# Sums over features and heads in the first sublayer by identity matmuls on TensorE

**Profile.** One profiled execution on the slowest core, in us unless ns is written; L12 is line 12 of the kernel. 1 busy time (PEld: TensorE's weight loads), 2 busy tenths in 40 slices (PEclk: granted clock), 3 DMA queues, 4 the chain that ended last, 5 costly groups with the idle time before them and its releaser, 6 DMA issues.

```text
span 973.4 us, 13492 instructions; the slowest of 8 cores (955.4 to 973.4 us)
## 1 busy us (share of the span) xinstructions
PE 764.3 (79%) x5020; PEld 511.1 (53%) x5020; DVE 589.8 (61%) x1439; ACT 398.0 (41%) x891; POOL 220.6 (23%) x280
## 2 busy tenths in 40 slices
PE   5000389998996769999998898789888987798987
PEld 3000365665565545665676555554564456456776
DVE  4999866454657877677237555654645347736653
ACT  1300035455465425664344453155413332564332
POOL 3445564123400415134000000000000120012121
PEclk8555688688798959998599999799986699799999
DMA  7940000000000000000010000110011001100000
GB/s 201 300 135 0 0 1 1 1 1 1 0 2 0 1 0 1 1 2 0 1 34 12 24 1 2 34 35 2 2 33 34 2 1 33 35 3 0 2 1 11
DMA packets 18769, 23.08 MB, mean 24 GB/s; under 512 B 4496, under 2 KB 15504, under 8 KB 18448
## 3 DMA queue, kind: packets, MB, share of 16 engines
q1 hardware_dynamic: 18704, 22.23, 7.8%
HBM read 15.47 MB, written 0.26 MB: 16 GB/s over the span
## 4 chain that ended last, share of the span: by engine, by line
PE 45%; DVE 33%; POOL 5%; ACT 5%; SPq 5%; issue 4%; DMA 2%; DVEq 1%; POOLq 0%; ACTq 0%
PE psum L1299 6%; PE psum L475 5%; SPq L955 4%; DVE maxima L1157 4%; PE psum L1371 2%; PE psum L502 2%; PE psum L483 2%; POOL rstd L430 2%; PE psum L1085 2%; PE psum L1060 2%; PE psum L1333 2%; DVE arena L678 2%; PE psum L1303 2%; DMA qk<-arena 2%; PE psum L1269 1%
## 5 line engine op out<-in xcount | busy, mean ns | idle before, releaser
L475 PE MATMUL psum<-L0a_wqkv,ident 128*128 128x192 f32 x766 | 177.3, 372 | 5.8 <-DMA L0a_wqkv<-in_L0a_wqkv 5.8
L475 PEld LDWEIGHTS psum<-L0a_wqkv,ident 128*128 128x128 f32 x766 | 142.1, 215 | 30.4 <-issue 29.4
L429 POOL TENSOR_SCALAR rstd<-mv 128x2 f32<-128x2 f32 (+3 forms) x56 | 12.2, 217 | 564.6 <-DVE mv L416 323.8
L1157 DVE TENSOR_REDUCE maxima<-psum 128x4 f32<-128x1024 f32 (+1 forms) x64 | 72.0, 1151 | 59.0 <-PE psum L1035 58.5
L926 ACT ACTIVATE arena<-psum 128x512 f32<-128x512 f32 (+1 forms) x128 | 69.5, 570 | 60.1 <-PE psum L1085 59.8
L483 PE MATMUL psum<-ident,tok 128*128 128x128 f32 x52 | 12.2, 322 | 96.7 <-DVE tok L656 84.5
L1299 PE MATMUL psum<-arena 64*128 64x128 f32 (+1 forms) x256 | 63.9, 379 | 0.9 <-ACT arena L1428 0.7
L1442 ACT ACTIVATE arena<-psum,maxima 128x128 f32<-128x128 f32 (+1 forms) x128 | 49.2, 391 | 36.6 <-DVE maxima L1510 35.9
L483 PEld LDWEIGHTS psum<-ident,tok 128*128 128x128 f32 x52 | 6.5, 155 | 104.4 <-DVE tok L656 85.5
L430 POOL TENSOR_TENSOR rstd<-rstd,minus_half 128x2 f32<-128x2 f32 (+3 forms) x58 | 56.6, 975 | 4.8
L1470 POOL TENSOR_TENSOR arena<-arena,minus_half 128x8 f32<-128x8 f32 x32 | 54.1, 1691 | 2.7
(11 more groups left out here) (423 smaller groups left out, 1689.7 us busy)
## 6 DMA issues: line engine op xcount, KB each, us to landing
qk<-arena SPq DMA_DIRECT2D x96, 64.0 KB
L1f_w<-in_L1f_w SPq DMA_DIRECT2D x2, 2048.0 KB, 15.5
L0f_wqkv<-in_L0f_wqkv SPq DMA_DIRECT2D x2, 768.0 KB, 8.2
L3b_dec<-in_L3b_dec SPq DMA_DIRECT2D x1, 768.0 KB, 8.7
L0f_w<-in_L0f_w SPq DMA_DIRECT2D x2, 341.0 KB, 8.7
L0a_w<-in_L0a_w SPq DMA_DIRECT2D x2, 256.0 KB, 5.6
L0f_wo<-in_L0f_wo SPq DMA_DIRECT2D x2, 256.0 KB, 8.5
L2f_w<-in_L2f_w SPq DMA_DIRECT2D x2, 256.0 KB, 9.2
```

The costliest lines, as they stand in the source:

```text
L475: pe.matmul(bank(s, quiet[s], 192, 320), w["ident"][:], w["L0a_wqkv"][:, 0:192], start=True, stop=True, skip_group_check=True)
L1157: dve.tensor_reduce(maxima[s][:, at:at + 4].rearrange("p (i h) -> p h i", h=2), psum[s][:, first * BANK:(first + 2) * BANK].rearrange("p ( ...
```

**Timings so far.**

| | before |
|---|---|
| three runs | 971.06, 981.15, 987.91 us; median 981.15 |
| profiled execution, its own time | 975.15 us |
| its span on the slowest core (core 0) | 973.4 us |
| spans of the eight cores | 955.4 to 973.4 us |
| granted TensorE clock, eight cores | 0.854 to 0.875 of full speed |
| TensorE matmul, VectorE, ScalarE, GpSimd busy | 764.3, 589.8, 398.0, 220.6 us |
| chain that ended last, by engine | TensorE 45%, VectorE 33%, GpSimd 5%, ScalarE 5% |

**Computes.**

```python
q = (x @ Wq.T)...reshape(b, n, 2 * H, D) * scale        # H = 16, D = 4
k = (x @ Wk.T)...reshape(b, n, 2 * H, D)
v = (x @ Wv.T)...                                       # b, H, n, 2 * D
att = jnp.einsum('bnqd,bnkd->bnqk', q, k)
att = jnp.nan_to_num(att)
att = jax.nn.softmax(att.astype(jnp.float32), axis=-1)
att6 = att.reshape(b, n, 2, H, 2, H)
att2 = att6[:, :, 0, :, 0, :] - lam * att6[:, :, 1, :, 1, :]
out = jnp.einsum('bnah,bhnd->bnad', att2, v)
out = _rmsnorm(out) * (1.0 - LAMBDA_INIT)
```

**Patch.** The products are laid out with the summed index outermost, and TensorE adds them up in PSUM by accumulating matmuls of the identity: four of 512 columns for each half of the scores, sixteen of 128 columns for the weighed values. VectorE reads scores and values from PSUM. A slot has two product buffers instead of one. ScalarE scales q and k by 2^-32 each, the limits are scaled alike, and the exponential scales back. `TURNS` and `WARM` are new throughout; a slot has no unread matmuls while its PSUM holds these sums.

```diff
-ARENA = 6434
+ARENA = 6720
+TINY = 2.0 ** -32
+TOP = FLT_MAX * TINY * TINY
...
         def L0a_buf(s):
-            return carve(s, 768, 2048, 1024, 1024, 256, 256, 256, 32, 32)
+            qkv, even, odd, ex, att, tmp, oa, mx, sm = carve(s, 768, 2048, 2048, 1024, 256, 256, 256, 32, 32)
+            return qkv, (even, odd), ex, att, tmp, oa, mx, sm
+        def L0a_scores(s, t):
+            return psum[s][:, (2 - 2 * t) * BANK:(4 - 2 * t) * BANK]
+        def L0a_factors(s, t, half, first):
+            qkv = L0a_buf(s)[0]
+            q = qkv[:, t * 384 + 64 * half:t * 384 + 64 * half + 64].rearrange("p (i d) -> p d i", d=4)[:, :, first:first + 8]
+            k = qkv[:, t * 384 + 128:t * 384 + 256].rearrange("p (j d) -> p d j", d=4)
+            pr = L0a_buf(s)[1][(3 * t + half) % 2].rearrange("p (d i j) -> p d i j", d=4, i=16)
+            return pr[:, :, first:first + 8], q.unsqueeze(3).to_broadcast([P, 4, 8, 32]), k.unsqueeze(2).to_broadcast([P, 4, 8, 32])
+        def L0a_weighed(s, t, first, z):
+            qkv, prod, ex, att, tmp, oa, mx, sm = L0a_buf(s)
+            pv = prod[(3 * t + 2) % 2].rearrange("p (h a d) -> p h a d", h=16, a=16)
+            v = qkv[:, t * 384 + 256:t * 384 + 384].rearrange("p (h d) -> p h d", d=8)
+            a = att.rearrange("p (a h) -> p h a", h=16)
...
                     for s in (yield 9 + 18 * t + 3 * half):
...
-                        dve_done(dve, dve.tensor_tensor(pr[:, 0:8], q[:, 0:8].unsqueeze(2).to_broadcast([P, 8, 32, 4]),
-                                                        k.unsqueeze(1).to_broadcast([P, 8, 32, 4]), ALU.mult))
-                    for s in (yield 11 + 18 * t + 3 * half):
-                        dve.wait_ge(*sig("products_ready", s).next(dve))
-                        done(dve, "products_used", dve.tensor_reduce(sc[:, half * 512:(half + 1) * 512],
-                                                                     prod.rearrange("p (i d) -> p i d", d=4), AX, ALU.add), s)
+                        dve.tensor_tensor(*L0a_factors(s, t, half, 0), ALU.mult).then_inc(*sig("mixes_ready", s).up())
...
-                    dve_done(dve, dve.tensor_scalar(ex, sc, 0.0, FLT_MAX, ALU.max, ALU.min))
-                    dve_done(dve, dve.scalar_tensor_tensor(sc, sc, 0.0, ex, ALU.min, ALU.add))
+                    sc = L0a_scores(s, t)
+                    dve.wait_ge(*sig("products_used", s).next(dve, 2))
+                    dve_done(dve, dve.tensor_scalar(ex, sc, 0.0, TOP, ALU.max, ALU.min))
+                    dve_done(dve, dve.scalar_tensor_tensor(ex, sc, 0.0, ex, ALU.min, ALU.add))
...
                 for s in (yield 22 + 18 * t):
-                    dve.wait_ge(*sig("values_ready", s).next(dve))
+                    dve.wait_ge(*sig("products_used", s).next(dve))
                     o = oa[:, t * 128:(t + 1) * 128]
-                    done(dve, "products_used", dve.tensor_reduce(o, prod.rearrange("p (o h) -> p o h", h=16), AX, ALU.add), s)
+                    dve_done(dve, dve.tensor_copy(o, L0a_scores(s, t)[:, 0:128]))
...
                         if t == 0 and half == 0:
                             pool.wait_ge(*sig("qkv_ready", s).next(pool))
-                        if half == 1:
+                        elif t == 1:
                             pool.wait_ge(*sig("products_used", s).next(pool))
...
-                act.activation(qkv[:, :, 0:128], ps[:, :, 0:128], ACT.Identity, scale=0.5)
-                act.activation(qkv[:, :, 128:384], ps[:, :, 128:384], ACT.Identity).then_inc(*sig("qkv_ready", s).up())
+                act.activation(qkv[:, :, 0:128], ps[:, :, 0:128], ACT.Identity, scale=0.5 * TINY)
+                act.activation(qkv[:, :, 128:256], ps[:, :, 128:256], ACT.Identity, scale=TINY)
+                act.activation(qkv[:, :, 256:384], ps[:, :, 256:384], ACT.Identity).then_inc(*sig("qkv_ready", s).up())
...
-                    act.activation(ex, sc, ACT.Exp).then_inc(*sig("exp_ready", s).up())
+                    act.activation(ex, ex, ACT.Exp, scale=1.0 / (TINY * TINY)).then_inc(*sig("exp_ready", s).up())
...
+            def add_up(step, t, part):
+                for s in (yield step):
+                    pe.wait_ge(*sig("mixes_ready", s).next(pe))
+                    pe.wait_ge(*sig("values_ready" if part == 2 else "products_ready", s).next(pe))
+                    quiet[s] = None
+                    terms, n = L0a_buf(s)[1][(3 * t + part) % 2], 128 if part == 2 else BANK
+                    at = 0 if part == 2 else part * BANK
+                    for k in range(2048 // n):
+                        last = pe.matmul(L0a_scores(s, t)[:, at:at + n], w["ident"][:], terms[:, k * n:(k + 1) * n], start=k == 0,
+                                         stop=k == 2048 // n - 1)
+                    last.then_inc(*sig("products_used", s).up())
+                    if t == 1 and part == 2:
+                        quiet[s] = 3
+            for t in range(TT):
+                yield from add_up(10 + 18 * t, t, 0)
+                yield from add_up(13 + 18 * t, t, 1)
+                yield from add_up(21 + 18 * t, t, 2)
```

More of the change, by code:

```diff
@@ L87 @@
     "gpsimd":
-        "01001100010101010100110110100000000111111111000000000111111111001010000000001111"
-        "111111000000000111111111000111010011010011000101011100010101010110100111",
+        "01001101001010110010101010001000001111111100000000011111111100100100000000111111"
+        "1111000000000111111111000111010011010101000100111100010101010110100111",
     "scalar":
-        "00110011010001001000100000010101001011010001011000101010101111011011010011010101"
-        "00000101011010001101001101100010101011011111001111011010100111001010010010000000"
@@ L93 @@
[L93 to L98, removed]
@@ L99 @@
-    "tensor":
[L100 to L109, removed]
@@ L110 @@
-    "vector":
[L111 to L120, removed]
+        "00101101010001001010000010010110000000001000101011010101110111011010111011001101"
@@ new lines @@
+        "00000110100110100000111001110010101010111110011111011010100110101010100100000000"
+        "01010010001101001101010101111010110110101011100101000100101000101100010011101101"
+        "01011011011110101110101001100110001000010011011100100100100011000011101000010011"
+        "01111101111101111101100110010010111011000001111101000001000110110100100000100001"
+        "00110001101011101011101111110110110111010000110110110010001001001111011101010101"
+        "00000000010101010010001001011011111011111011101011100010010111010000011101010100"
@@ new lines @@
+        "10010000000001010101000101011011111011101110111111011100100101100110101100101111",
+    "tensor":
+        "00110011001011010000010110010011000100101101000100000000010010101000101010110110"
+        "11010101101011001011110101001010110101011001010001101010010110000101011101010111"
+        "01111001111111010010110000000000100100011001001101010010101000010110111010101010"
+        "11001011010110101101100010100101110010010110110100101101010010101110101011100111"
+        "11110101000100100010100000001001010110010101011010010101010111010101111001111010"
+        "10010110100101001001101110110101111111110010001000000000000010100101101010100101"
+        "10110110011011011100110111001010010111101010010011000101101110011111111100100100"
+        "00000000110010101100101001100110001101000111111101011101101110011010111010010100"
+        "00000000101001001010110001010010011011011000111110110111011011101110110010100110"
+        "0110101010110011010101101111",
@@ new lines @@
+    "vector":
+        "00101100001101011001011100011100100001001101010000110011001100001000010100101101"
+        "10110110110110100100001011011000011110001101010011110101011011000101000100101001"
+        "01100100110101100101000101011001010010001110100110110110110110110111010100100001"
+        "11000010010001110100110110111101110111011000010010011010000110001110100001001101"
+        "01001111101101011010001010111010001100101010010111100101110101011110010110010111"
+        "10000100010001001001000101100110001001011110111100101100011100100100110111101011"
+        "11010011100110100101111000001100010001010101000010011010111010011111010101001110"
+        "00101011101010110010110100110110100010101000011010110101101000101001110101110010"
+        "10110001100101010100101011011010011000010110101110100111010110011100011010111101"
+        "0111",
@@ L121 @@
     "sync":
-        "0000111011000011101100010110110001011011",
+        "0000111011000101101100011010110001011011",
 }
 WARM = (
[12 rows of a table removed]
[13 rows of a table added]
 )
@@ L639, in L0a_buf @@
         def L0a_buf(s):
-            return carve(s, 768, 2048, 1024, 1024, 256, 256, 256, 32, 32)
+            qkv, even, odd, ex, att, tmp, oa, mx, sm = carve(s, 768, 2048, 2048, 1024, 256, 256, 256, 32, 32)
[13 more added lines that the diff above has]
+            a = att.rearrange("p (a h) -> p h a", h=16)
```

(60 more changed lines are left out.)

**Predicted.** VectorE was taken to bound the first sublayer (busy 94.35 of 98 us): 27 us of sums removed, less 3 given back and 4 of latency, is 20 us, with a warmer TensorE 22, giving 958 us, range 942 to 974.

**After the run.** New time over old: 0.9479, so faster.

The changed kernel takes 915.68 us (median of 4 runs, 914.82 to 925.37) against 976.11 us before; the ratio is 0.9479, with a 95% interval of 0.9362 to 0.9597. Some executions of a kernel come out over 1.5% slower than its fastest, and every ratio here compares the others alone (of the kernel before 965.55 and 971.06 us), so it is not the ratio of the medians.

A forecast was written before the change was run, and what follows sets the result against it.

The forecast's parts named there:

- The first step: First sublayer, about 15 to 113 us: VectorE bounds it; taking 27.4 us of reductions off it nets 20 us.
- TensorE's latency: First sublayer: each sum stands between products and softmax; 3 to 6 us of this expected to show.
- the clipping passes: First sublayer, VectorE: four passes reading PSUM, 1.23 us each in place of 0.7; with four short copies some 3 us.
- The price of the sums: First sublayer, TensorE: 2.9 us per half of the scores, 5.1 us per tile's values, 43 us in all at clock 0.84.
- the argument that they would fit at 0.54 as well: First sublayer: at granted clock 0.54 the sums would take 67 us on TensorE, still under VectorE's 70 us.
- The step that failed: Rest of the kernel: same work in a new order, worth a few us either way.
- The rival that was named: Whole kernel slower, about 1001 us: TensorE stays at 0.54, half of 67 us exposed, later stages 10 us more; chance 0.04.
- The small bonus: Stretch behind the first sublayer, at 0.84 before: a warmer TensorE adds a little to the 20 us, 22 us in all.

**Why the prediction was wrong.**

**What it rested on.** The first step said that VectorE bounds the first sublayer, and that moving 27 us of sums from it to TensorE would shorten it by some 20 us net. The bound was right: with the sums alone put back on VectorE the first sublayer took 159.1 us in place of 125.2. The size came near: the second slot's first sublayer ended 19.5 us earlier (144.7 to 125.2 us, means of eight cores), the first slot's 13.8 us (126.1 to 112.3). Of TensorE's latency 3 to 6 us were to show, and VectorE waited 5.3 us for the sums on core 0.

A part of that agreement is luck, as terms that were not in the sum cancelled. On VectorE the new layout made the products of q and k dearer by 9.1 us (13.7 to 22.8) and the squares of the values by 4.2 us. Against it, the clipping passes, which were to cost 2 us more, took 2.7 us less (12.5 to 9.8), VectorE's own products with the values 2.4 us less (6.2 to 3.8), and 5.9 us of the first slot's next sublayer moved behind the end of the second slot's first.

The price of the sums was misread, too. They were put at 43 us, from 723 ns for a matmul of 512 columns, but that is the mean of one row, and an f32 matmul leaves two in the trace: the eight rows that it was read from are four matmuls and took 4.9 us. Priced so, with 5.2 us for sixteen matmuls of 128 columns, an estimate is 32 x 4.9 / 4 + 64 x 5.2 / 16 = 60 us at the clock of 0.84, and some 93 us at 0.54, above the 70 us that VectorE was to keep. They took 52 us, and did not become the bound, because the granted clock there rose from 0.54 to 0.88; the argument that they would fit at 0.54 as well does not hold.

**The step that failed.** "The rest of the kernel keeps its work in a new order, worth a few us either way." It was worth 38 us (816.0 to 778.1 us behind the first sublayer), twice the first sublayer's gain, and the new order there, with its unread matmuls, is the main cause of the measured outcome. With the old first sublayer and only the orders and the unread matmuls (those whose result nobody reads) behind it new, the kernel took 933.6 us (ratio 0.966 to before); with the new first sublayer and those of before behind it, 960.4 us (ratio 0.9935, under 1% faster). A re-laid order of some 2,300 stages was priced without a row for it. There was one to be read: TensorE was on 45% of the chain of waits, and behind the first sublayer, where it was busy 722 of 826 us, the granted clock was 0.89 on core 0, with 11% of the clock to be had.

**How the order brought it.** The part behind the first sublayer went from 816.0 to 778.1 us with the same matmuls to do. TensorE's busy time fell by 27 us of these 38, its idle time by 11 us, while its time at half clock (granted 0.5, 1.2 GHz) fell from 153.6 to 87.9 us; half of that difference is 33 us, so the clock has the size to carry the 27. The gain lies where that time fell: the second slot's sublayers two to nine took 640.8 us before and 603.1 after, with 143.4 and 77.7 us at half clock, and its sublayers ten to sixteen 175.3 and 175.0 us, with 10.2 us at half clock in both. That is weak for the last five, as TensorE's real matmuls stand in the same order there; the eighth sublayer, at full clock in both, went from 35.0 to 32.7 us. The largest single piece lies in the fourth sublayer, the second of local attention. Before, three stretches of core 0 around a short pause of TensorE:

```profile
440.00:456.00 16.00, 13.99 (x71) 7.97 (x71) 14.31 (x31) 7.91 (x22) 11.97 (x12) 1.00 0.00 0
456.00:490.00 34.00, 33.93 (x127) 21.52 (x127) 9.51 (x34) 12.06 (x41) 0.89 (x2) 0.50 0.00 1
490.00:510.00 20.00, 18.18 (x119) 14.84 (x118) 7.81 (x25) 8.80 (x19) 1.05 (x4) 0.99 0.13 37
```

The timeline around the start of the middle one shows the pause, 1.26 us of waiting for GpSimd, and two unread matmuls (four rows) ahead of the fall and two behind it, 0.81 and 1.65 us:

```profile
450.55 0.81 PE L475 MATMUL psum<-L0a_wqkv,ident 128*128 128x192 f32 x4
...
453.76 0.33 PE L1320 MATMUL psum<-ident,arena 128*128 128x128 f32 x1
455.34 0.66 PE L1280 MATMUL psum<-ident,arena 128*128 128x128 f32 x4 [1.26 <-POOL arena L1476]
...
458.45 1.65 PE L475 MATMUL psum<-L0a_wqkv,ident 128*128 128x192 f32 x4
```

After, the same place in the sublayer:

```profile
383.00:399.00 16.00, 13.96 (x83) 8.74 (x81) 13.51 (x30) 8.55 (x20) 11.53 (x12) 1.00 0.00 1
399.00:410.00 11.00, 11.00 (x35) 7.51 (x36) 4.08 (x14) 4.24 (x12) 0.76 (x2) 0.53 0.01 1
410.00:440.00 30.00, 28.83 (x167) 18.02 (x167) 22.49 (x53) 18.61 (x54) 12.06 (x12) 1.00 0.00 1
```

Before, TensorE ran at 1.2 GHz for 34 us after that pause, without a gap; after, for some 10 us behind three pauses of 0.4 to 0.9 us. The new first sublayer with the old order behind it has the long stretch again (38 us at 0.51 on core 0, and on five of the eight cores). The sublayer that holds it took 161.8 us before and 150.8 us after between the ends of the third and of itself in the second slot (means of eight cores): 11 of the 38 us.

A pause is not all that stands ahead of a fall. In the changed kernel the clock fell at 150 us, in the first local sublayer, after ten us in which TensorE was busy 9.70 us and no pause reached 0.3 us:

```profile
140.00:150.00 10.00, 9.70 (x62) 6.01 (x62) 7.20 (x21) 6.13 (x26) 1.97 (x3) 1.00 0.00 0
150.00:160.00 10.00, 10.00 (x39) 5.73 (x36) 8.85 (x20) 4.79 (x15) 6.14 (x6) 0.51 0.00 0
```

A pause of 1.16 us at 560 us, on the other hand, was followed by no fall. What sets a fall off, and what ends it, these runs do not show.

**That the time follows the clock** was shown at fixed orders: without the unread matmuls behind the first sublayer the changed kernel had 382 us at half clock there and took 966.6 us, its whole gain gone. The orders come first, though: with the unread matmuls back at their old places the new orders kept most of the gain (927.7 us), and with the old orders the new places cost 42 us (1002.2 against 960.4 us). What stays open is which exchanges in the orders did it; they were not tried one by one.

**The rival that was named,** sums exposed at a low clock and a worse order behind, did not occur. The small bonus that was forecast from a TensorE coming warm into the next stretch is hardly to be seen: that stretch, at 0.84 before, ran at 0.86. Further behind there was none: with the sums back on VectorE, TensorE ran at 0.61 up to the end of the first sublayer, and the part behind it took 775.8 us, no more than in the changed kernel.

**What to carry to other kernels.**

A change that brings new orders has two changes in it. Before calling the order worth "a few us", read how long TensorE works at half clock behind it, which the granted clock by stretch shows: here it was 153.6 of 816 us. Where TensorE is the bound, look at what stands ahead of each long stretch at half clock; ahead of the longest one here it was a pause of 1.26 us, ahead of another none, and filling a single pause on purpose was not tried. Unread matmuls that hold the clock are placed for one order: under the other order the same number of them cost 42 us here, so their places have to be measured again with every new order.

**What the runs showed of the hardware.**

- TensorE stayed at half clock for 34 us in which it was busy 33.93 us. The Trainium skill, "TensorE: Matmul & The Clock Gate", section "What's actually happening", has the default state throttled and says that "activity releases the throttle"; the run without unread matmuls agrees (0.78 in place of 0.94), but here a TensorE without a gap stayed throttled for 34 us, and the measurement decides. That the clock was really down shows in the matmuls: two unread ones, four rows of the trace, took 0.81 us ahead of that stretch and two of the same shape 1.65 us in it.
- A VectorE product of 1024 f32 that reads one factor at a stride of four elements took 1.97 us with no GpSimd product beside it, and 4.24 us beside one; contiguous, the ordinary pass of that size took 1.23 us. A reduction of 2048 f32 took 3.66 us when its terms lay 512 elements apart and 3.62 us at 128, against 2.28 us with neighbouring terms. The Trainium skill, "SBUF — State Buffer", section "Door 1: The DMA port swizzle", states that consecutive accesses within one line of 16 bytes get full bandwidth and that crossing to a new line pays a penalty; both rows agree with it. These two timeline rows of the changed kernel show the product beside a GpSimd one and alone:

```profile
13.75 4.24 DVE L694 TENSOR_TENSOR arena<-arena 128x1024 f32<-128x1024 f32 x1 [2.50 <-ACT arena L787]
23.85 1.97 DVE L694 TENSOR_TENSOR arena<-arena 128x1024 f32<-128x1024 f32 x1
```
